# Batch pairs in the partition halves, bank-half outputs, and new queue orders in an attention kernel

## The chip, the cores and the metric

The kernel runs on one core of a Trainium2 chip. Its time is the device time of one launch in microseconds (us). Five engines work from in-order queues of their own: PE (TensorE, matrix products and transposes), DVE (VectorE), ACT (ScalarE), POOL (GpSimd) and SP (SyncE, which here only issues transfers). They meet at semaphores.

## The reference

All arithmetic is float32; B = S = 64, D = 128, 16 heads of width 8, 8 experts.

```python
q, k, v = heads(layernorm(x) @ Wq.T + bq), heads(ctx @ Wk.T + bk), heads(ctx @ Wv.T + bv)
scores = einsum('bhqd,bhkd->bhqk', q, k) / sqrt(8)
attn = softmax(scores, axis=-1)
x = x + merge(einsum('bhqk,bhkd->bhqd', attn, v)) @ Wo.T + bo
# ffn: top-2 of 8 experts on layernorm(x); an expert picked more than cap = 640
# times by the 4096 tokens is dropped as a whole (keep = counts <= cap)
x = x + sum over kept picked experts of weight * expert(layernorm(x))
```

With these inputs every expert is picked more than 640 times, so the expert part adds nothing. The kernel computes the gates, counts the picks and branches around the experts.

## The kernel before

The 64 batches go in G = 8 groups of 8 batches (512 tokens). For each group:

- DVE takes layer norm statistics (`ln1`), POOL the inverse root (`inverse_root1`), and DVE (groups 0 to 2) or POOL (later groups) the four instructions of `normalise`, which write `xn`. PE transposes it (`transpose_xn`), ACT copies it out (`copy_xnT`).
- PE projects K, Q and V (`k_proj`, `q_proj`, `v_proj`; contexts come in already transposed). ACT copies K and Q to SBUF (`copy_k`, `copy_q`).
- K and Q are each split into three bfloat16 parts whose sum is the float32 number: the high part by DVE (`hi_k`), the rest by POOL, the middle part by DVE (`mid_k`), the low part by POOL (`rests_k` holds both POOL steps). SP then sends the parts to the operand tiles `Kn` and `Qs`: six transfers of 128 KB for each, one for each of six part products, to every eighth partition (`spread_k`, `spread_q`). A head's score is so one bfloat16 product over 64 partitions (8 rows for each of the 8 dimensions). A seventh row carries the shift below.
- PE computes scores in four units a group (`scores(g, i)`, 32 products of 64x64 into the two banks of `sc`), DVE takes each row's negated maximum from a unit (`row_max`), splits the maxima into bfloat16 parts (`shift_parts`), PE transposes these (`transpose_shift`), ACT copies them and sends them into the shift row (`copy_shift`). PE then computes the scores again, transposed and shifted (`scores_t`), and ACT takes the exponential of each unit (`exps`).
- `weigh` multiplies V with the probabilities. A column of ones in V gives the sums. ACT copies the result (`copy_o`), PE transposes it (`transpose_o`), DVE divides (`quotients`), PE transposes back (`transpose_back`), ACT copies (`copy_attn`), PE multiplies with Wo, adds the residual and computes the gate logits (`mix`), ACT copies (`residual`), SP stores.
- At the end DVE finds each token's two experts (`gates`), PE counts, and DVE sets a flag (`keep_known`) which every engine reads before it ends.

All orders are written out by hand. The loop runs `scores_t` of group g beside scores of g+1 and g+2, the products of g-1, and the projections of g+3; `xn` is made for g+4. In the partition halves of a score bank lie two heads of one batch. `weigh` starts when all four exponentials of a group are there, and the first `weigh` of a group also waits for the residual of the one before. The core of POOL's loop, and the end of PE's:

```python
for g in range(G):                    # POOL
    if g + LEAD < G:                  # LEAD = 3
        rests_k(g + LEAD)
        rests_q(g + LEAD)
    if g + 4 < G:
        normalise(g + 4)
...
        transpose_xn(g + 4)           # PE, last quarter of its loop
    if g >= 1:
        transpose_back(g - 1)
    scores_t(g, 3)
    if g + 2 < G:
        scores(g + 2, 1)
    if g >= 1:
        mix(g - 1)
```

Line numbers that the profile names: L379 `xn`, L385/L387 rest and low part of K, L392/L394 of Q, L457 exponential, L486 copy of the shift, L592 to L598 statistics, L624 middle part of K, L649 maximum, L667 last split of the maxima, L674/L678 quotients, L825/L830/L841 projections of K, Q, V, L835 transposes of `xn`, L858 scores, L874 `scores_t`, L883 transposes of the shift, L896 `weigh`, L906/L914 transposes of the output, L924/L925 `mix`, L291/L302 transfers of K and Q, L703 to L707 gates, L781 the flag.

## Time and profile before

| | us |
|---|---|
| median of 3 timed runs (201.76 to 202.02) | 201.86 |
| the profiled execution, its own time | 203.33 |
| its span, first to last instruction | 201.5 |
| PE busy, of the span | 135.1 |
| ACT, DVE, POOL busy | 98.6, 97.6, 63.5 |
| mean granted TensorE clock, share of full speed | 0.813 |

Busy times are read with care: matmuls are pipelined, and a busy engine is not one at its peak. An engine's idle time costs only where the chain that ends last runs through it.

### The profile page before, as it was taken

How to read it: one execution, taken by the hardware profiler on the slowest of the kernel's cores; microseconds unless marked ns; L12 is line 12 of the kernel's file. 1: busy time of each engine (PE TensorE's matmuls, PEld its weight loads, DVE VectorE, ACT ScalarE, POOL GpSimd, SP SyncE). 2: the span in 40 equal slices, each digit the busy share in tenths (PEclk: the TensorE clock that was granted, in tenths of full speed). 3: DMA queues.
4: the chain of work that ended last, by engine and by line, in shares of the span. 5: the costliest groups of instructions: out<-in, count | busy, mean ns of one | idle time of the engine just before them, and what ended most of it. 6: DMA issues, size and time to landing. Idle time of an engine off the chain costs nothing.

```text
span 201.5 us, 8335 instructions
## 1 busy us (share of the span) xinstructions
PE 135.1 (67%) x3749; PEld 103.5 (51%) x3749; DVE 97.6 (48%) x256; ACT 98.6 (49%) x142; POOL 63.5 (31%) x68
## 2 busy tenths in 40 slices
PE   7845964158548844985397719998669869796610
PEld 7522533143435533764385619677558657575500
DVE  3588476916704680468146602575425413074260
ACT  8416750139519640953093707488164456754200
POOL 7354465462870467044704370242000000000000
PEclk9985555555975997899889985999957979999975
DMA  6809978992376057334714461315530300101010
GB/s 189 238 0 220 224 194 236 220 217 93 86 205 175 3 148 199 112 101 121 206 59 122 126 163 46 120 35 154 153 116 0 107 7 16 57 3 55 0 52 5
DMA packets 25638, 23.09 MB, mean 115 GB/s; under 512 B 2369, under 2 KB 23233, under 8 KB 25537
## 3 DMA queue, kind: packets, MB, share of 16 engines
q1 hardware_dynamic: 24848, 21.62, 39.8%
q10 hardware_dynamic: 752, 0.92, 1.5%
q8 instruction: 30, 0.49, 1.0%
q14 instruction: 8, 0.06, 0.1%
HBM read 7.33 MB, written 2.10 MB: 47 GB/s over the span
## 4 chain that ended last, share of the span: by engine, by line
PE 37%; POOL 17%; issue 14%; ACT 13%; DVE 11%; DMA 2%; SPq 1%; ACTq 1%; POOLq 0%
POOL xn L379 8%; PE o L896 6%; DVE neg_max L649 4%; PE sc L858 4%; PE o L906 4%; POOL kp L387 3%; PE st L874 3%; PE xb L835 3%; PE o L914 3%; PE o L924 3%; POOL qp L394 3%; PE xb L841 3%; PE xb L825 3%; PE xb L830 3%; ACT probs L457 3%
## 5 line engine op out<-in xcount | busy, mean ns | idle before, releaser
L649 DVE TENSOR_REDUCE neg_max<-sc 128x16 f32<-128x1024 f32 x32 | 39.2, 1226 | 54.6 <-PE sc L858 54.6
L457 ACT ACTIVATE probs<-st 128x1024 f32<-128x1024 f32 x32 | 32.9, 1030 | 21.9 <-PE st L874 17.8
L835 PE MATMUL xb<-cst,xn 128*128 128x128 f32 x32 | 7.8, 389 | 28.7 <-POOL xn L379 25.8
L896 PE MATMUL o<-probs,Vs 128*32 128x64 f32 x1024 | 19.7, 223 | 4.4 <-issue 2.9
L896 PEld LDWEIGHTS o<-probs,Vs 128*32 128x32 f32 x1024 | 16.0, 111 | 12.4 <-issue 10.5
L385 POOL TENSOR_TENSOR rest_k<-kf,kp 128x512 f32<-128x512 f32 x8 | 9.2, 1155 | 37.6 <-DVE kp L620 37.6
L835 PEld LDWEIGHTS xb<-cst,xn 128*128 128x128 f32 x32 | 5.3, 202 | 30.4 <-issue 29.1
L874 PE MATMUL st<-Qs,Kn 64*64 64x64 bf16 x1024 | 16.7, 208 | 5.9 <-issue 4.6
L858 PE MATMUL sc<-Kn,Qs 64*64 64x64 bf16 x1024 | 17.0, 214 | 5.2 <-DVE neg_max L649 4.0
L480 ACT ACTIVATE attnT<-o 128x512 f32<-128x512 f32 x8 | 4.8, 597 | 31.7 <-PE o L914 31.7
L858 PEld LDWEIGHTS sc<-Kn,Qs 64*64 64x64 bf16 x1024 | 13.5, 126 | 10.8 <-DVE neg_max L649 7.4
L874 PEld LDWEIGHTS st<-Qs,Kn 64*64 64x64 bf16 x1024 | 12.7, 120 | 12.0 <-issue 9.8
L924 PE MATMUL o<-wts,attnT 128*128 128x136 f32 x64 | 15.1, 321 | 1.4 <-ACT attnT L480 1.3
L379 POOL TENSOR_SCALAR xn<-xin,mv,r 128x128 f32<-128x128 f32 x20 | 15.9, 803 | 0.1
L830 PE MATMUL xb<-xnT,wts 128*128 128x512 f32 x16 | 11.8, 829 | 4.3 <-ACT kf L443 3.9
L674 DVE RECIPROCAL recip<-o 128x64 f32<-128x64 f32 x8 | 4.5, 558 | 21.1 <-PE o L906 21.1
L925 PE MATMUL o<-cst,xT 128*128 128x136 f32 x64 | 13.4, 294 | 0.0
L387 POOL TENSOR_TENSOR kp<-rest_k,kp 128x512 bf16<-128x512 f32 x8 | 10.2, 1276 | 10.2 <-DVE kp L624 10.2
L394 POOL TENSOR_TENSOR qp<-rest_q,qp 128x512 bf16<-128x512 f32 x7 | 8.4, 1204 | 15.2 <-DVE qp L635 15.2
L825 PE MATMUL xb<-ctx,wts 128*128 128x512 f32 x16 | 12.7, 890 | 0.1
L924 PEld LDWEIGHTS o<-wts,attnT 128*128 128x128 f32 x64 | 11.1, 215 | 2.3 <-ACT attnT L480 1.9
L906 PE MATMUL o<-cst,o_sb 128*128 128x128 f32 x64 | 10.5, 316 | 2.5 <-ACT o_sb L474 2.5
(82 smaller groups left out, 231.6 us busy)
## 6 DMA issues: line engine op xcount, KB each, us to landing
Qs<-qp SPq DMA_DIRECT2D x48, 128.0 KB
Kn<-kp SPq DMA_DIRECT2D x45, 128.0 KB, 2.9
xin<-x_nat SPq DMA_DIRECT2D x8, 256.0 KB, 4.2
ctx<-ctx_t SPq DMA_DIRECT2D x8, 256.0 KB, 4.0
xT<-x_t SPq DMA_DIRECT2D x8, 256.0 KB, 3.5
out<-x SPq DMA_DIRECT2D x8, 256.0 KB, 2.4
Qs<-zeros SPq DMA_DIRECT2D x8, 64.0 KB
Qs<-shiftT ACTq DMA_DIRECT2D x8, 64.0 KB
```

The source lines that it names most:

```text
L379: last = pool.tensor_scalar(xn[:, t, :], xin[g % RING][:, t, :], mv1[:, g, t, 0:1], r1[:, g, t:t + 1], ALU.subtract, ALU.mult)
L387: pool.tensor_tensor(kp[g % 2][:, 2, :], rest_k[:, :], kp[g % 2][:, 1, :], ALU.subtract).then_inc(k_parts, 1)
L457: act.activation(probs[g % 2][:, 2 * i:2 * i + 2, :].rearrange("p s n -> p (s n)"), st[:, :], ACT.Exp, scale=SCALE).then_inc(exp_done, 1)
L649: dve.tensor_reduce(dst, sc[:, :].rearrange("q (r b k) -> q r b k", r=2, k=S), AX.X, ALU.max, negate=True).then_inc(max_done, 1)
L825: pe.matmul(xb[0][:, :], wts[:, W_K:W_K + D], ctxs[g][:, :], start=True, stop=True).then_inc(k_mm, 1)
L830: pe.matmul(xb[0][:, :], wts[:, W_Q:W_Q + D], xnT[:, :], start=True, stop=True).then_inc(q_mm, 1)
L835: last = pe.transpose(xb[1][:, t * P:(t + 1) * P], xn[:, t, :], ident)
L858: last = pe.matmul(sc[64 * c:64 * c + 64, r * GT + b * S:r * GT + (b + 1) * S], Qs[slot][rows, 2 * i + c, cols], Kn[slot][rows, 2 * i + c, ...
L874: last = pe.matmul(st[64 * c:64 * c + 64, r * GT + b * S:r * GT + (b + 1) * S], Kn[slot][rows, 2 * i + c, cols], Qs[slot][rows, 2 * i + c, ...
L896: last = pe.matmul(o2[32 * j:32 * j + 32, q * GT + b * S:q * GT + (b + 1) * S], Vs[g % 2][:, PAIRS * b + ORDER[s], :], probs[g % 2][:, s, ...
L906: last = pe.transpose(o2[:, (2 * t + q) * P:(2 * t + q + 1) * P], o_sb[:, q, t * P:(t + 1) * P], ident)
L924: pe.matmul(dst, attnT[:, t * P:(t + 1) * P], rhs_attn, start=True, stop=False)
```

## The change

- The partition halves of a score bank hold two batches of one head instead of two heads of one batch. Batches are placed anew in x and in the output (`PLACE`, on the host), and the weights' head order follows.
- V of a group is four matmuls of 128x128 instead of sixteen of 64 output rows; the shift has four transposes of 64 columns instead of eight of 32, and its copy is 64x512 instead of 32x1024.
- `weigh(g, i)` needs exponential i alone. Everything from `weigh` to `residual` works on a bank half of four batches (`out_bank(g, n)`): `copy_o`, `transpose_o`, `quotients`, `transpose_back`, `copy_attn`, `mix` and `residual` come twice a group, each at half the size. The last group uses the banks of `sc` in place of those of `o2`.
- The six product rows, 0 to 5 of each eight, become 0, 4, 1, 5, 2, 6, and the shift's row 6 becomes 3. In the first group ACT sends three of K's and now also three of Q's transfers.
- The maxima of group 0 are taken in bank halves (`scores_half`, `max_half`).
- All orders change: POOL's loop has `normalise(g + 4)` first, then Q, then K; statistics, loads, fills and exponentials move. SP sends Q before K, and waits for the last stores after the flag. ACT sends the shift (`send_shift`) later than it copies it.
- The count covers the first seven groups; only if it leaves an expert under the cap is the eighth counted too.

The core of the diff, by queue (the branch that computes experts changes too; it isn't taken):

```diff
+ROWS = [0, 4, 1, 5, 2, 6]
+SHIFT_ROW = 3
...
+PLACE = [4 * (b // 4) + 2 * (b % 2) + b // 2 % 2 for b in range(GB)]
...
+        def out_bank(g, n):
+
+            both = sc if g == G - 1 else o2
+            return both[:, n * GT:(n + 1) * GT]
...
@@ SP
             load_x(0)
+            load_wqk()
             load_ctx(0)
+            load_consts()
             load_x(1)
             load_ctx(1)
+            load_w()
+            load_x(2)
+            load_ident()
+            load_ctx(2)
+            load_x(3)
             clear_shift(0)
+            load_xt(0)
+            clear_shift(1)
+            load_x(4)
+            load_xt(1)
             spread_k(0)
             spread_q(0)
             spread_k(1)
+            load_ctx(3)
             spread_q(1)
...
+            for g in range(0, 8):
+                if 2 <= g < 7:
+                    load_xt(g + 1)
+                if g < 5:
+                    clear_shift(g + 3)
                 if g >= 2:
                     store(g - 2)
+                if g < 5:
+                    spread_q(g + 3)
+                    spread_k(g + 3)
...
@@ POOL
+            rest_of_k(2)
+            low_k(2)
             normalise(3)
+            rest_of_q(2)
+            low_q(2)
             inverse_root1(4)
+            for g in range(0, 8):
+                if g < 4:
                     normalise(g + 4)
+                if g < 5:
+                    rest_of_q(g + 3)
+                    low_q(g + 3)
+                    rest_of_k(g + 3)
+                    low_k(g + 3)
+                if g < 3:
                     inverse_root1(g + 5)
...
@@ ACT
+            for g in range(1, 5):
+                copy_k(g + 3)
                 exps(g, 0)
+                copy_o(g - 1, 0)
+                copy_o(g - 1, 1)
+                copy_q(g + 3)
                 exps(g, 1)
+                copy_shift(g + 1)
                 exps(g, 2)
+                copy_attn(g - 1, 0)
+                copy_v(g)
+                copy_attn(g - 1, 1)
+                send_shift(g + 1)
+                residual(g - 1, 0)
+                residual(g - 1, 1)
+                if g < 4:
+                    copy_xnT(g + 4)
                 exps(g, 3)
...
@@ DVE
+            ln1(3)
+            mid_k(1)
             normalise(2)
             hi_q(1)
+            ln1(4)
+            mid_q(1)
+            max_half(0)
+            max_half(1)
             hi_k(2)
+            max_half(2)
+            max_half(3)
             mid_k(2)
+            max_half(4)
...
+            for g in range(1, 5):
+                row_max(g + 1, 2)
+                row_max(g + 1, 3)
+                shift_parts(g + 1)
+                quotients(g - 1, 0)
+                bias_x(g)
+                hi_q(g + 3)
+                quotients(g - 1, 1)
+                row_max(g + 2, 0)
+                mid_q(g + 3)
+                hi_k(g + 3)
+                row_max(g + 2, 1)
+                if g < 3:
                     ln1(g + 5)
+                mid_k(g + 3)
...
+            links = gates(range(0, GATE_SPLIT), 0)
+            quotients(7, 0)
+            quotients(7, 1)
+            links = gates(range(GATE_SPLIT, G - 1), links)
+            count()
...
@@ PE
+                for pair in range(BP):
+                    cols = slice(pair * P, (pair + 1) * P)
+                    last = pe.matmul(xb[0][:, cols], ctxs[g][:, cols], wts[:, W_V:W_V + D], start=True, stop=True)
...
+            def weigh(g, i):
+                pe.wait_ge(exp_done, UNITS * g + i + 1)
+                if i == 0:
                     pe.wait_ge(v_done, g + 1)
+                    if g == G - 1:
+                        pe.wait_ge(max_done, 2 * UNITS * G)
+                    elif g >= 1:
                         pe.wait_ge(x1_done, 2 * g)
...
+            for g in range(1, 5):
+                scores(g + 1, 2)
+                weigh(g - 1, 0)
+                weigh(g - 1, 1)
+                pe.wait_ge(v_done, g)
+                k_proj(g + 3)
                 scores_t(g, 0)
+                scores(g + 1, 3)
+                weigh(g - 1, 2)
+                weigh(g - 1, 3)
+                pe.wait_ge(k_copied, g + 4)
+                q_proj(g + 3)
+                transpose_o(g - 1, 0)
                 scores_t(g, 1)
+                pe.wait_ge(xnT_done, g + 4)
+                transpose_shift(g + 1)
+                transpose_o(g - 1, 1)
+                transpose_back(g - 1, 0)
                 scores_t(g, 2)
+                scores(g + 2, 0)
+                pe.wait_ge(q_copied, g + 4)
                 v_proj(g)
+                transpose_back(g - 1, 1)
+                scores_t(g, 3)
+                scores(g + 2, 1)
+                mix(g - 1, 0)
+                mix(g - 1, 1)
+                if g < 4:
                     pe.wait_ge(shift_copied, g + 2)
                     transpose_xn(g + 4)
```

## Rows read from the trace of the kernel before

**Rows 1.** The page's slices of 5 us: granted TensorE clock in tenths.

```profile
PEclk9985555555975997899889985999957979999975
```

**Rows 2.** Busy time by stage (stretch, us, busy us of each engine, clock, DMA share, GB/s).

```profile
61.50:81.20 19.70, 13.21 (x424) 9.59 (x414) 8.98 (x25) 10.60 (x14) 8.89 (x9) 0.85 0.47 133
...
126.50:139.50 13.00, 12.70 (x461) 9.62 (x460) 8.83 (x16) 9.33 (x15) 4.87 (x4) 1.00 0.39 113
139.50:156.80 17.30, 13.02 (x457) 11.25 (x459) 7.39 (x12) 8.17 (x15) 0.00 (x0) 0.80 0.30 84
...
184.90:201.50 16.60, 4.38 (x31) 3.28 (x29) 4.90 (x19) 2.54 (x6) 0.00 (x0) 0.79 0.06 18
```

**Rows 3.** The chain of waits in group 2 of the loop (start us, us, what).

```profile
86.81 1.24 DVE neg_max L649
...
89.34 1.27 POOL kp L387
...
94.42 1.15 POOL qp L394
95.57 3.19 POOL xn L379 x4
98.90 1.09 PE xb L835 x4
```

**Rows 4.** Timeline of the head (start us, us, engine, line, operation, [idle before]).

```profile
33.41 0.23 DVE L667 TENSOR_TENSOR neg_parts<-neg_rest,neg_parts 128x64 bf16<-128x64 f32 x1
...
38.13 1.01 POOL L372 TENSOR_TENSOR r<-var,power 128x4 f32<-128x4 f32 x1 [2.92 <-DVE var L598]
...
39.24 3.14 POOL L379 TENSOR_SCALAR xn<-xin,mv,r 128x128 f32<-128x128 f32 x4
...
43.55 0.64 PE L874 MATMUL st<-Qs,Kn 64*64 64x64 bf16 x32
```

**Rows 5.** Timeline of PE's matmuls in group 5.

```profile
140.90 1.10 PE L896 MATMUL o<-probs,Vs 128*32 128x64 f32 x63 [0.33 <-issue]
...
142.89 0.21 PE L874 MATMUL st<-Qs,Kn 64*64 64x64 bf16 x1
144.90 0.44 PE L874 MATMUL st<-Qs,Kn 64*64 64x64 bf16 x31 [1.80 <-issue]
...
149.25 0.32 PE L874 MATMUL st<-Qs,Kn 64*64 64x64 bf16 x8 [1.71 <-issue]
```

**Rows 6.** Groups of instructions by line and shape (busy us, mean ns | idle before).

```profile
L649 DVE TENSOR_REDUCE neg_max<-sc 128x16 f32<-128x1024 f32 x32 | 39.2, 1226 | 54.6 <-PE sc L858 54.6
L457 ACT ACTIVATE probs<-st 128x1024 f32<-128x1024 f32 x32 | 32.9, 1030 | 21.9 <-PE st L874 17.8 <-ACT shiftT L486 4.1
...
L486 ACT ACTIVATE shiftT<-xb 32x1024 bf16<-32x1024 bf16 x8 | 8.0, 1000 | 5.2 <-PE xb L883 5.2
...
L592 DVE BATCH_NORM_STATS2 stats<-xin 128x6 f32<-128x128 f32 x32 | 6.9, 279 | 2.8 <-DMA xin<-x_nat 2.8
...
L624 DVE CAST kp<-rest_k 128x512 bf16<-128x512 f32 x8 | 3.4, 419 | 0.7 <-POOL rest_k L385 0.7
```

**Rows 7.** One line's instructions: SP's transfers of K's products (issue ns).

```profile
L291 SPq DMA_DIRECT2D Kn<-kp x45: 537/604/1857, 14.3 to 137.6; - x45
...
DMA to landing us min/median/max: 2.3/2.9/4.6
```

**Rows 8.** Timeline of the end: first gate instruction, and the flag.

```profile
192.35 0.22 DVE L703 TENSOR_REDUCE top<-logits 128x8 f32<-128x64 f32 x1 [3.83 <-ACT x L501]
...
196.75 0.15 DVE L781 CAST any_keep_i<-any_keep 128x1 int32<-128x1 f32 x1
```

**Rows 9.** Timeline of the head: POOL and DVE side by side.

```profile
13.03 1.27 POOL L387 TENSOR_TENSOR kp<-rest_k,kp 128x512 bf16<-128x512 f32 x1 [1.26 <-DVE kp L624]
...
13.32 1.53 DVE L640 TENSOR_TENSOR rest_q<-qf,qp 128x512 f32<-128x512 f32 x1
...
15.34 0.69 DVE L643 TENSOR_TENSOR qp<-rest_q,qp 128x512 bf16<-128x512 f32 x1
```

More of the change, by code:

```diff
@@ new lines, in operands_landed, with scores @@
+            def operands_landed(g):
+                slot, use = ring(g, RING)
+                pe.wait_ge(k_in[slot], K_SPREAD * use)
+                pe.wait_ge(q_in[slot], Q_SPREAD * use)
+            def scores(g, i):
+                if i == 0:
+                    operands_landed(g)
+                pe.wait_ge(max_done, 2 * (UNITS * g + i))
+                for p in (2 * i, 2 * i + 1):
+                    for rows, out_rows, at, q_cols, k_cols in tiles(p):
+                        last = pe.matmul(sc[out_rows, at], Qs[g % RING][rows, p, q_cols], Kn[g % RING][rows, p, k_cols],
+                                         start=True, stop=True)
+                last.then_inc(s_mm, 2)
@@ L861, in scores, with scores_half @@
+            def scores_half(h):
+                if h == 0:
+                    operands_landed(0)
+                if h >= 2:
+                    pe.wait_ge(max_done, h - 1)
+                for p in (h // 2 * 2, h // 2 * 2 + 1):
+                    for rows, out_rows, at, q_cols, k_cols in tiles(p, (h % 2,)):
+                        last = pe.matmul(sc[out_rows, at], Qs[0][rows, p, q_cols], Kn[0][rows, p, k_cols],
+                                         start=True, stop=True)
                 last.then_inc(s_mm, 1)
@@ new lines, in mix @@
+            def mix(g, n):
+                pe.wait_ge(attn_copied, 2 * g + n + 1)
+                if n == 0:
+                    pe.wait_ge(xt_biased, g + 1)
+                if g == 0 and n == 0:
+                    pe.wait_ge(setup_dve, 5)
+                for c in range(2):
+                    cols = slice((2 * n + c) * P, (2 * n + c + 1) * P)
+                    dst = out_bank(g, n)[:, c * DX:(c + 1) * DX]
+                    pe.matmul(dst, attnT[:, cols], rhs_attn, start=True, stop=False)
+                    last = pe.matmul(dst, xT[g % XT_RING][:, cols], rhs_x, start=False, stop=True)
+                last.then_inc(mix_mm, 1)
@@ new lines, in _ @@
+            pe.wait_ge(q_copied, 3)
+            k_proj(3)
+            scores(1, 2)
+            scores_t(0, 0)
+            scores(1, 3)
+            scores_t(0, 1)
+            pe.wait_ge(k_copied, 4)
+            q_proj(3)
+            scores_t(0, 2)
+            scores(2, 0)
+            pe.wait_ge(xnT_done, 4)
+            transpose_shift(1)
+            pe.wait_ge(q_copied, 4)
+            v_proj(0)
+            scores(2, 1)
+            pe.wait_ge(shift_copied, 2)
+            transpose_xn(4)
@@ L1024, in _ @@
-            pe.matmul(st_half[0][:, 0:G * NT * E], onesb[:, :], picked[:, :], start=True, stop=True).then_inc(count_mm, 1)
+            scores(6, 2)
+            weigh(4, 0)
+            weigh(4, 1)
+            weigh(4, 2)
+            weigh(4, 3)
+            scores_t(5, 0)
+            transpose_o(4, 0)
+            transpose_o(4, 1)
+            scores(6, 3)
+            scores_t(5, 1)
+            transpose_back(4, 0)
+            pe.wait_ge(v_done, 5)
+            v_proj(5)
+            mix(4, 0)
@@ new lines, in _ @@
+            transpose_back(4, 1)
+            scores_t(5, 2)
+            scores(7, 0)
+            mix(4, 1)
+            scores(7, 1)
+            pe.wait_ge(shift_copied, 6)
+            transpose_shift(6)
+            scores_t(5, 3)
+            weigh(5, 0)
+            weigh(5, 1)
+            weigh(5, 2)
+            weigh(5, 3)
+            pe.wait_ge(v_done, 6)
+            v_proj(6)
+            transpose_o(5, 0)
+            transpose_o(5, 1)
+            scores_t(6, 0)
+            scores(7, 2)
@@ new lines, in _ @@
+            transpose_back(5, 0)
+            transpose_back(5, 1)
+            scores_t(6, 1)
+            scores(7, 3)
+            mix(5, 0)
+            scores_t(6, 2)
+            mix(5, 1)
+            pe.wait_ge(shift_copied, 7)
+            transpose_shift(7)
+            scores_t(6, 3)
+            pe.wait_ge(v_done, 7)
+            v_proj(7)
+            weigh(6, 0)
+            weigh(6, 1)
+            weigh(6, 2)
+            weigh(6, 3)
+            scores_t(7, 0)
+            transpose_o(6, 0)
@@ new lines, in _ @@
+            scores_t(7, 1)
+            weigh(7, 0)
+            transpose_back(6, 0)
+            transpose_o(6, 1)
+            scores_t(7, 2)
+            mix(6, 0)
+            transpose_back(6, 1)
+            weigh(7, 1)
+            scores_t(7, 3)
+            mix(6, 1)
+            weigh(7, 2)
+            weigh(7, 3)
+            transpose_o(7, 0)
+            transpose_o(7, 1)
+            transpose_back(7, 0)
+            transpose_back(7, 1)
+            mix(7, 0)
+            mix(7, 1)
```

788 lines of the change are left out of this document (401 added, 387 removed).

## The prediction

> **What bounds the kernel now.** I read the slices of the page first, then the busy time by stage, then the chain of waits, and the timeline only where the chain stops. The slices show a TensorE clock that stands at its 1.2 GHz level (a 5 in the row) from about 15 to 50 us, where PE had little to do, and near 2.4 GHz later [rows 1]. The busy time by stage says how the stages differ [rows 2]. Group 1 of the main loop (from 61.5 us) takes 19.7 us with PE busy for 13.2 of them, and groups 2 and 3 are like it. The stretch from 126.5 to 139.5 us does a whole group of work, projections included, in 13.0 us: PE is busy for 12.70 at a granted clock of 1.00. That is what a group costs when PE sets the pace. From 139.5 the projections are gone and a group still takes 17.3 us.
>
> The chain of waits says what fills the other 7 us of a 20 us group [rows 3]: a score maximum on DVE, the low part of K on POOL, the low part of Q five microseconds later, and only then the four `xn` instructions, because POOL has them last in its queue. PE's queue has `transpose_xn` in front of the last `scores_t` and the `mix`, so PE stands still until POOL is through, and the next group's maxima, from which DVE comes to K and Q, start late again. It is a ring through four in-order queues.
>
> The head has the same shape [rows 4]. The maxima of group 0 are done and split at 33.64 us, but the first `scores_t` begins at 43.55: it stands in PE's queue behind the transposes of group 3, whose `xn` POOL starts only at 39.24, after a root at 38.13 that waited 2.92 us for statistics queued on DVE behind six maxima.
>
> PE has a limit of its own [rows 5]. After the gap that ends at 140.90 there are 63 + 32 + 32 + 1 matmuls, each with its weight load, that is 256 instructions; then PE stops inside a `scores_t`, with nothing to wait for, and goes on at 144.90. The next stop ends at 149.25. So 256 instructions take 4.0 and 4.35 us here, though PE ran the first of these stretches in 2.2 us. I read the stops as instruction supply.
>
> **The change by stage. Head and group 0 (before: to 61.5 us).** Statistics of groups 3 and 4 move in front of the maxima, `xn` of group 3 goes before Q of group 2 on POOL, and group 0's maxima are taken in bank halves, so that PE fills one half while DVE reduces the other. A whole reduction is 1.23 us [rows 6]; eight halves at half of it are 4.9 us, without the ping-pong between PE and DVE. I put the split maxima at 31.8 instead of 33.64. What is late next is the shift: four transposes (0.6), a copy of 64x512 (nearest: the 32x1024 copy at 1.00 [rows 6]; half as many elements per partition, 0.6), then the transfer, which no row times; the K products land in 2.3 to 4.6 us, median 2.9 [rows 7]. That gives 36.5, and PE is then still in `k_proj(3)` and a scores unit, so the first `scores_t` starts at about 38 (36.5 to 41). Group 0 then runs without the POOL ring: ACT's queue holds four exponentials at 1.03 [rows 6], one fill, Q's copy, the shift's copy and issue, and V's copies, some 9 us with small waits. The loop starts at 47 to 48; I add 1 us because DVE and POOL stretch each other in the head (below). 61.5 becomes 48.5: **-13.0** (bounds -16 and -6). Loads that move in front of the first products fill a slot of idle DMA and cost nothing; if they still run at 14 us, the first products land 2 us late, which the upper bound holds.
>
> **Main loop, groups 1 to 4 (before: 61.5 to 139.5, 78.0 us).** POOL does `xn(g+4)` first; `transpose_xn(g+4)` is PE's last entry, some 6 us after. PE: 12.70 [rows 2], plus 0.6 for `transpose_xn` (not in that stretch; 1.09 at the low clock [rows 3]), less about 0.3 for four shift transposes instead of eight; V by four matmuls instead of sixteen has the same columns and I count it at nothing (0 to -0.1). That is 13.0 to 13.3. The supply: 921 instructions in that stretch, less 48 for V and 8 for the shift, plus 8 for `xn`, are 873 or 3.4 blocks of 256; at 3.6 us (that stretch's own rate) to 4.35 us a block, 12.3 to 14.8, at 4.0 us 13.6. ACT was busy for 9.33 of that stretch and DVE for 8.83 [rows 2]; with `copy_xnT`, statistics, and copies and quotients in halves, each with its fixed part, I count 11 to 12 and 11, both under PE. ACT's last exponential now stands behind the residual and `copy_xnT`, and `scores_t(g+1,0)` waits for it, with four matmul groups behind it on PE; it is done 1.8 us into the next group and wanted at 2.5. Work that was hidden comes near the path now: K. DVE takes `hi_k` only after `row_max(g+2,0)`, then `row_max(g+2,1)`, for two groups statistics, then `mid_k`; POOL's low part; SP's six issues behind Q's six; the landing; and `scores(g+3,0)`, behind which `v_proj`, `transpose_back`, two score units and the `mix` stand on PE. From one `scores(.,0)` to the next: maxima 1.23 twice, casts 0.42 three times, statistics 4 x 0.28 and 0.4 of small ones [rows 6], POOL 1.27 [rows 3], issues 6 x 0.60, landing 2.9 [rows 7], and about 0.5 of waits, 13.5 us; with SP's queue still in Q's issues, which now come first, 14.3. The new product rows change only where a transfer lands; I count them at nothing (0 to -0.6, the landing at its shortest). So PE's 13.3, the supply's 13.6 and K's 13.5 to 14.3 lie within a microsecond of each other. I take 14.5 a group, and 1 us once, because a clearing of V stands on ACT ahead of group 1: 59.0. SP has `store(g-2)` ahead of the products, but its residual ended in the group before, so nothing waits behind it. **-19.0** (bounds: 12.7 a group, -27; K at its slowest, below, -3).
>
> **Last three groups up to the last `weigh` (before: 139.5 to 184.9, 45.4 us).** `weigh(g,i)` now needs one exponential instead of four, outputs go by bank halves, and the last group writes to the score banks, so it doesn't wait for the residual. The matmuls left are 1204 with their loads, 9.4 blocks; at 4.0 us 37.6, plus about 4 where exponentials pace PE: 41.5. **-3.9** (bounds -9, the matmuls' own time, and 0).
>
> **End (before: 184.9 to 201.5, 16.6 us).** There the order is copy, transposes, quotients, back, mix, residual, then gates from 192.35, a count, and a flag at 196.9, with 4.6 us behind it [rows 8]. The count now covers seven groups, so the gates of group 6 follow the quotients of group 7 and don't wait for its mix and residual: 2.8 to the quotients (an estimate: two half copies, four transposes and one half's quotients), 4.7 for gates and count (before 4.6 [rows 8]), 4.6 behind the flag, 12.1; SP's waits for the stores move behind the flag, and the last store is done by then. **-4.5** (bounds -5.5 and -3).
>
> Sum: 13.0 + 19.0 + 3.9 + 4.5 = 40.4; the span 201.5 becomes 161.1. The profiled execution took 203.33, 1.83 more than its span, and the median of the timed runs 201.86 is 0.36 above that span. I give the time as a median: 161.1 + 0.4 = 161.5 us.
>
> **Where the skill speaks.** Rows first: while POOL ran an instruction of 1.27 us from 13.03, a DVE subtraction of two SBUF operands that began at 13.32 took 1.53, and nearly the same form without POOL beside it 0.69 [rows 9]. The Trainium skill, SBUF — State Buffer (SBUF: two separate sides), says that DVE and GpSimd share a port pair, held for a whole instruction by whichever starts first, and that a DVE instruction with two SBUF inputs needs it; the trace agrees. It speaks against `xn` first on POOL, since `shift_parts` would fall into it; by it the sum would be some 6 us higher (next part).
>
> For the supply the rows show stops of 1.8 us. The Trainium skill, Runtime: NRT & Kernel Launch (Instruction fetch mechanics), says that instructions come in blocks of 256 and that crossing a block is mostly hidden. The block is what the rows show; the hiding isn't. By it the time would be that of the second rival.
>
> **Rivals.**
> - Port: three two-operand instructions of `shift_parts` meet `xn` at about 5 us into the loop and wait up to 0.8 us each (four `xn` in 3.19 [rows 3]); PE needs the split maxima 0.9 us later, so it loses 1.5 of 2.4. Four groups: +6, **167.5**. For it: [rows 9]. Against: the operands are 64 elements. Chance 0.15.
> - Supply hidden: loop 13.3, tail 37 (the matmuls' 34 plus 3): 4.8 + 4.5 less, **152**. For it: 126.5 to 139.5 ran without long stops. Against: [rows 5]. Chance 0.13.
> - K's ring sets the pace: with one issue of Q's six and one of K's at 1.86 instead of 0.60, and the landing at 4.6 [rows 7], 14.3 becomes 18.5 us, and four groups give +16: **177.5**. It decides from 14.5 us on. Against: those are single worst cases. Chance 0.14.
> - The change doesn't do what it says: another queue ring of 20 us replaces POOL's, and only tail and end gain: **193**. Against: I find no wait with that sum. Chance 0.05.
> - Slower: the stops make PE idle and its clock is granted at 1.2 GHz through loop and tail, as it is in the head [rows 1]. Doubling 12.70 bounds it at 25.4 a group; matmuls that wait for issue don't double, so 22: 48.5 + 88 + 57 + 13, **207**. It is slower than before once a group exceeds about 20.5. Against: about 0.8 to 1.00 was granted in the stages from 61.5 on [rows 2]. Chance 0.05.
>
> **Numbers.** The forecast has 0.48, with 155 to 168 as its own range. For 8 in 10 the range takes in the hidden supply and K's ring: 152 to 180. Only the last two rivals end at or above the old time, or near it. About 0.2% is what a measurement of this kernel can tell from no change: faster 0.93, within it 0.02, slower 0.05.
>
> **What would show it.** First `scores_t` near 38 us; `xn` of POOL done some 5 us before its transposes; loop groups of 14 to 15 us with PE busy over 12.5 of them; stops inside matmul rows of 1 to 2 us; no gates between the last residual and the flag but those of group 6, which run beside the mix. It would be wrong if PE waited in each group for `k_in` at `scores(.,0)` or for `neg_parts`, or if the clock in the loop were below 0.8.

## The result, and the profile after

The changed kernel takes 161.26 us, median of four runs (160.57 to 163.59), beside 201.94 us for the kernel before on the same chip; the ratio is 0.80 with a 95% interval of 0.792 to 0.808. The forecast was 161.5. The profiled execution took 161.77 us with a span of 159.9. Medians here are over all timed executions of a kernel; ratios leave out those more than 1.5% above its fastest.

The sum came out within a quarter of a microsecond of the median, but its terms did not. In the view of busy time by stage of the changed kernel a group ends where its successor's third scores unit begins (stretch, us, busy us and instructions of PE, weight loads, DVE, ACT, POOL, then clock, DMA share, GB/s):

```profile
47.88:67.36 19.48, 14.82 (x432) 11.51 (x432) 11.30 (x28) 12.02 (x21) 10.14 (x10) 0.82 0.48 132
67.36:80.67 13.31, 12.72 (x435) 9.99 (x434) 10.88 (x27) 10.15 (x19) 8.94 (x9) 1.00 0.67 193
80.67:96.42 15.75, 12.83 (x433) 10.02 (x432) 9.89 (x22) 10.13 (x19) 9.37 (x10) 1.00 0.62 172
96.42:110.85 14.43, 12.30 (x429) 9.45 (x428) 9.15 (x16) 9.70 (x17) 4.00 (x4) 1.00 0.54 147
110.85:151.15 40.30, 33.54 (x1205) 28.95 (x1204) 19.85 (x42) 25.87 (x48) 1.40 (x2) 0.92 0.29 79
151.15:159.90 8.75, 4.15 (x29) 3.24 (x29) 4.67 (x21) 2.61 (x8) 0.00 (x0) 1.00 0.21 63
```

| stage | before | forecast | after | change: forecast, measured |
|---|---|---|---|---|
| head and group 0 | 61.5 | 48.5 | 47.9 | -13.0, -13.6 |
| groups 1 to 4 | 78.0 | 59.0 | 63.0 | -19.0, -15.0 |
| to the last `weigh` | 45.4 | 41.5 | 40.3 | -3.9, -5.1 |
| end | 16.6 | 12.1 | 8.8 | -4.5, -7.8 |
| span | 201.5 | 161.1 | 159.9 | -40.4, -41.6 |

The loop gave 4.0 us less than forecast, the end 3.3 and the tail 1.2 more. Groups 1 to 4 took 19.5, 13.3, 15.8 and 14.4 us where I had put 14.5 for each. What PE waited for (engine, tile, line, releaser: us in total, times, longest) says why. First the longest line of the kernel before, then the changed kernel's:

```profile
PE xb L835 <- POOL xn L379: 25.8, 5, 5.2
```

```profile
PE sc L1032 <- DMA Kn<-kp: 8.6, 4, 4.2
PE sc L1032 <- DVE neg_max L766: 3.2, 6, 1.0
PE st L1058 <- issue: 2.8, 2, 1.6
PE sc L1032 <- issue: 2.1, 3, 1.0
```

The five waits for POOL's `xn`, the ring in [rows 3], are gone from this list. In their place PE waits four times at `scores(.,0)` (L1032) for K's product rows. The chain of waits around the longest of them, in group 1 (start us, us, what):

```profile
46.54 1.17 POOL qp L430
...
48.32 1.37 SPq L316
...
51.67 2.19 SPq L316
...
53.96 0.54 SPq L303
...
57.13 3.63 DMA Kn<-kp
...
60.80 0.64 PE sc L1032 x25
```

SyncE issues Q's six transfers (L316) and only then K's six (L303). The six of Q took from 47.73 to 53.86 us, 6.1 in place of the 3.6 that six times 0.60 make [rows 7], because one took 1.37 and one 2.19 us. The timeline of the same stretch shows that K's low part was there before K's turn came, and next to it POOL's `xn` and two subtractions of `shift_parts` on DVE:

```profile
50.11 1.15 POOL L419 TENSOR_TENSOR kp<-rest_k,kp 128x512 bf16<-128x512 f32 x1 [0.54 <-DVE kp L730]
...
52.35 3.13 POOL L407 TENSOR_SCALAR xn<-xin,mv,r 128x128 f32<-128x128 f32 x4
...
53.62 0.44 DVE L789 TENSOR_TENSOR neg_parts<-neg_max,neg_parts 128x64 bf16<-128x64 f32 x1
54.10 0.56 DVE L790 TENSOR_TENSOR neg_parts<-neg_rest,neg_parts 128x64 bf16<-128x64 f32 x1
```

K was ready at 51.26 and first issued at 53.96. `xn` was done at 55.48, and its transposes began at 66.83, so POOL has 11 us to spare there. The wait of 4.2 us, from 56.6 to 60.8 us, has a second price, in the page's slices of 4 us:

```profile
PEclk9977995555599975899999999999998699996999
```

The slice from 60 us has a granted clock of 0.5, the 1.2 GHz level; the clock fell at 58.2, during the wait, and rose at 65.0. The stage has 0.82, and PE needed 14.8 us of busy time for what took it 12.7 in the next group.

PE's own stops are there too. In the timeline of PE in group 3, a scores unit breaks off 21 matmuls in, with nothing to wait for:

```profile
83.40 0.35 PE L1032 MATMUL sc<-Kn,Qs 64*64 64x64 bf16 x21
84.79 0.28 PE L1032 MATMUL sc<-Kn,Qs 64*64 64x64 bf16 x11 [1.04 <-issue]
```

In the timeline of the end, the first gate of group 6 and the flag stand at

```profile
153.79 0.18 DVE L824 TENSOR_REDUCE top<-logits 128x4 f32<-128x32 f32 x1
...
157.71 0.15 DVE L841 CAST any_keep_i<-any_keep 128x1 int32<-128x1 f32 x1
```

where before they stood at 192.35 and 196.75 of 201.5 [rows 8]. The gates run beside the mix, as the prediction had it; behind the flag 2.0 us are left, not 4.6. What stands there is the branch around the experts on PE's queue, first in the kernel before, then in the changed one (duration in ns: least, median, longest):

```profile
L1027 PEldq COMPARE_BRANCH  x1: 3351/3351/3351, 197.8 to 197.8; - x1
```
```profile
L1297 PEldq COMPARE_BRANCH  x1: 243/243/243, 159.0 to 159.0; - x1
```

### The profile page after: what moved, and what is told of

Read it like the earlier page. It is cut to its first block, busy times and chain, and to the rows that moved or that the text cites. A ratio compares the mean times of both kernels' runs of the same rounds, so it can differ in the third digit from the quotient of the medians.

```text
span 159.9 us, 8044 instructions
## 1 busy us (share of the span) xinstructions
PE 126.0 (79%) x3553; PEld 97.5 (61%) x3553; DVE 100.5 (63%) x268; ACT 98.2 (61%) x158; POOL 63.5 (40%) x68
## 3 DMA queue, kind: packets, MB, share of 16 engines
q1 hardware_dynamic: 24416, 21.23, 47.7%
## 4 chain that ended last, share of the span: by engine, by line
PE 38%; SPq 17%; DVE 15%; DMA 12%; issue 9%; POOL 5%; ACT 2%; ACTq 1%; DVEq 0%; POOLq 0%
SPq L316 9%; SPq L303 6%; PE o L1084 6%; DMA Kn<-kp 5%; PE xb L996 5%; PE sc L1032 4%; DMA Qs<-qp 4%; DVE neg_max L766 4%; PE xb L1011 3%; PE st L1058 3%; DMA xin<-x_nat 3%; PE o L1111 2%; PE xb L992 2%; POOL qp L430 2%; PE xb L1003 2%
## 5 line engine op out<-in xcount | busy, mean ns | idle before, releaser
L766 DVE TENSOR_REDUCE neg_max<-sc 128x16 f32<-128x1024 f32 x28 | 34.2, 1222 | 24.4 <-PE sc L1032 23.9
L1032 PE MATMUL sc<-Kn,Qs 64*64 64x64 bf16 x896 | 14.5, 208 | 14.8 <-DMA Kn<-kp 8.6
L1032 PEld LDWEIGHTS sc<-Kn,Qs 64*64 64x64 bf16 x896 | 11.2, 120 | 19.1 <-DMA Kn<-kp 9.1
L1058 PEld LDWEIGHTS st<-Qs,Kn 64*64 64x64 bf16 x1024 | 12.1, 116 | 12.4 <-issue 8.5
L1084 PE MATMUL o<-probs,Vs 128*32 128x64 f32 x896 | 15.7, 226 | 0.8 <-issue 0.6
L518 ACT ACTIVATE Vs<-xb 64x512 f32<-64x512 f32 x16 | 9.4, 590 | 9.9 <-PE xb L1011 9.8
L426 POOL TENSOR_TENSOR rest_q<-qf,qp 128x512 f32<-128x512 f32 x7 | 8.1, 1154 | 18.6 <-DVE qp L737 18.6
L797 DVE RECIPROCAL recip<-o 128x32 f32<-128x32 f32 x14 | 4.9, 353 | 16.6 <-PE o L1092 16.6
L1111 PE MATMUL o<-wts,attnT 128*128 128x136 f32 x56 | 12.3, 302 | 0.0
L1112 PE MATMUL o<-cst,xT 128*128 128x136 f32 x56 | 11.1, 279 | 0.0
L494 ACT ACTIVATE kf<-xb,wts 128x512 f32<-128x512 f32 x8 | 5.5, 686 | 8.0 <-PE xb L992 8.0
L992 PE MATMUL xb<-ctx,wts 128*128 128x512 f32 x16 | 10.1, 717 | 0.3 <-DMA ctx<-ctx_t 0.2
L526 ACT ACTIVATE o_sb<-o 128x512 f32<-128x512 f32 x14 | 7.7, 597 | 4.3 <-PE o L1084 4.2
L400 POOL TENSOR_TENSOR r<-var,power 128x4 f32<-128x4 f32 x8 | 8.7, 1094 | 3.4 <-DVE var L703 3.4
```

Source lines behind the costliest of these rows:

```text
L766: dve.tensor_reduce(neg_max[:, :, 2 * i:2 * i + 2, :].rearrange("q r l b -> q r (l b)"), sc[:, :].rearrange("q (r m k) -> q r m k", r=2, k ...
L992: pe.matmul(xb[0][:, :], wts[:, W_K:W_K + D], ctxs[g][:, :], start=True, stop=True).then_inc(k_mm, 1)
L1032: last = pe.matmul(sc[out_rows, at], Qs[g % RING][rows, p, q_cols], Kn[g % RING][rows, p, k_cols], start=True, stop=True)
L1058: last = pe.matmul(st[out_rows, at], Kn[slot][rows, p, k_cols], Qs[slot][rows, p, q_cols], start=True, stop=True)
L1084: last = pe.matmul(dst, Vs[g % 2][:, pair * H + 4 * i + j, :], probs[g % 2][:, i, at:at + S], start=True, stop=True)
L1111: pe.matmul(dst, attnT[:, cols], rhs_attn, start=True, stop=False)
```

## The experiments

All times are medians of three or more runs; "span" is that of one profiled execution. The kernel before took 201.8 to 203.9 us on the chips of these runs. A table of the stages of every run stands at the end of this section.

### One order alone: `xn` on POOL

**Undone in the changed kernel.**

```diff
-                if g < 4:
-                    normalise(g + 4)
                 rest_of_q(g + 3)
...
+                if g < 4:
+                    normalise(g + 4)
```

> The changed kernel with one order undone: in its loop POOL normalises group g+4 last, behind the residues of Q and K, as the kernel before did; the pairing, the bank halves and all other orders stay. Theory 1 (xn first on POOL is the main gain of the loop): xn comes some 6 us later in each group, the transpose of xn waits for POOL again in groups 1 to 3, each of these grows from about 14.5 towards 20 us, and the kernel takes 175 to 185 us. Theory 2 (the other orders and the shorter POOL work carry the gain, and POOL would have time for either order): 160 to 165 us, with no wait of a transpose for POOL above 1 us.

180.33 us; ratio to before 0.90 (0.888 to 0.912); span 178.6. PE's waits have POOL back in four places (before: 25.8 us in five):

```profile
PE xb L1003 <- POOL xn L407: 24.4, 4, 8.2
```

The first theory. Three of the groups take 19.8 to 20.8 us, and K's waits fall from 8.6 to 0.8 us, since K has time to land while PE waits for `xn`.

**Done alone in the kernel before.**

```diff
+                if g + 4 < G:
+                    normalise(g + 4)
                 rest_of_k(g + LEAD)
...
-                if g + 4 < G:
-                    normalise(g + 4)
```

> The kernel before with one order of the change alone: in its loop POOL normalises group g+4 first. Theory 1 (the order alone breaks the ring of waits from POOL's xn through K and Q back to POOL): the groups of the loop fall from 19.5 to about 14.5 us, and the kernel takes 178 to 184 us. Theory 2 (the residues of Q and K come as much later as xn comes earlier, and the wait moves to them): 190 to 201 us, with TensorE waiting for the K transfers at the scores in place of xn.

180.17 us; ratio 0.897 (0.888 to 0.906); span 179.2. Of five waits for `xn`, 25.8 us in sum, one is left:

```profile
PE xb L835 <- POOL xn L379: 5.2, 1, 5.2
```

The first theory again, from the other side: moving two lines is worth 22.3 us of span, over half of the whole change. The two together say more. With this order alone, the stretch from the loop's start to the last `weigh` (56.94 to 160.44) takes 103.5 us; in the changed kernel (47.88 to 151.15) it takes 103.3. So all that the change does beyond `xn` shows in the head and the end only: in loop and tail together it was taken back (loop 61.0 us with the order alone, 63.0 in the changed kernel; tail 42.5 and 40.3). With the order alone no wait for K's rows stands in PE's list: that kernel still sends K ahead of Q, and the change turned the two round.

### What took it back: K's transfers

**K ahead of Q everywhere.**

```diff
-                    spread_q(g + 3)
                     spread_k(g + 3)
+                    spread_q(g + 3)
...
+                hi_k(g + 3)
                 row_max(g + 1, 3)
                 shift_parts(g + 1)
+                mid_k(g + 3)
...
```

On POOL K's residue goes ahead of Q's in the same way, and on DVE in the head too.

> The changed kernel with K's split into three terms and K's transfers put ahead of Q's, on VectorE, on GpSimd and in SyncE's list, in the head and in the loop. Theory 1 (the K transfers set the pace of most groups): the four waits of TensorE for K rows at the first scores of a group, 8.6 us in sum, vanish, the loop's second group falls from 19.5 to about 15 us, and the kernel takes 152 to 155 us. Theory 2 (another limit stands just behind the K transfers: TensorE's own instructions, or Q's rows, which come later instead): 158 to 163 us, with waits for Q's rows or pauses inside TensorE's rows in place of those for K.

157.75 us (155.27 to 158.67), 3.5 below the changed kernel's 161.26 (160.57 to 163.59); span 155.3. In PE's waits the line for K's rows is gone:

```profile
PE st L1058 <- issue: 4.8, 5, 1.6
PE sc L1032 <- issue: 3.7, 5, 1.4
...
PE sc L1032 <- DMA Qs<-qp: 1.1, 1, 1.1
...
PE o L1084 <- issue: 1.4, 2, 0.9
```

Between the two theories, nearer to the second in time. K's 8.6 us went to zero and the first loop group from 19.5 to 14.9, as the first said. But the gain in span is 4.6 us, since the stops with nothing to wait for grew from 6.8 to 11.8 us over the kernel (8.5 in the second execution of the changed kernel, below). Loop and tail take 98.0 us at a clock of 0.98:

```profile
48.58:146.60 98.02, 84.28 (x2928) 67.81 (x2928) 61.97 (x129) 67.66 (x121) 31.56 (x32) 0.98 0.48 131
```

**Five of K's six transfers left out from group 3 on.**

```diff
-                    if g or n >= BY_ACT:
+                    if (1 <= g < 3) or (g == 0 and n >= BY_ACT) or (g >= 3 and n == 0):
```

> The changed kernel in which, from group 3 on, only the first of the six transfers of K's product rows is issued; it leaves out five of K's six product rows for groups 3 to 7 (the rows of older groups stand there). SyncE has five issues of some 0.6 to 1.8 us fewer in each group, and K's first row lands 3 to 4 us earlier. Theory 1 (the K transfers set the pace): the 8.6 us of TensorE's waits for K rows go, and the kernel takes 151 to 155 us. Theory 2 (TensorE's own instructions set it): less than 3 us are gained, 158 to 162 us.

153.44 us; ratio 0.769 (0.759 to 0.779); span 149.9. The first theory: no line of PE's waits names `Kn`, and loop and tail take 93.5 us. It leaves out part of the work, so it is not a bound for K's order alone: 25 transfers of 128 KB are missing as well.

**The changed kernel once more.**

> The changed kernel once more, on the same chip as the three others, to see how far the waits for K's rows differ between two executions of one program. Theory 1 (the waits come from the order of the queues): three or four waits for K's rows again, 6 to 10 us in sum, 160 to 163 us. Theory 2 (they were a chance of that execution): less than 4 us of them, and 156 to 159 us.

161.94 us (159.1 to 163.49); span 159.9. The first theory:

```profile
PE sc L1032 <- DMA Kn<-kp: 7.5, 3, 3.4
```

How long they are differs (2.7 in group 1, 3.4 in group 3, 1.4 in group 4; in the first execution 4.2, 1.2 and 1.7, and 1.6 in the tail), and so the loop took 65.7 us here and 63.0 in the first execution. The waits come from the order of the queues, and their size goes with how long SyncE's issues take: in the six executions with these orders and no work put under the wait, the one in group 1 was 2.7 us where Q's and K's sets took 9.4 us together and 4.3 us where they took 11.1; twelve issues of 0.60 are 7.2.

**Work put under the wait.**

```diff
+                pe.wait_ge(max_done, 2 * (UNITS * g + i))
+                if i == 0 and g >= 3:
+                    for _ in range(64):
+                        pe.matmul(sc[0:32, 0:8], onesb[:, 0:32], onesb[:, 0:8], start=True, stop=True)
                 if i == 0:
                     operands_landed(g)
```

> The changed kernel with 64 small matmuls of 8 columns, whose result is not used, put ahead of the wait for the K rows at the first scores of groups 3 to 7. Theory 1 (in the groups in which TensorE waits for K rows the time is free): the waits of 4.2, 1.2, 1.7 and 1.6 us shrink, only the last groups grow, and the kernel takes 161 to 164 us. Theory 2 (TensorE's instructions, 128 more in each of five groups, some 2 us each by 4.0 us for 256, set the pace): 169 to 172 us.

168.85 us; ratio 0.835 (0.826 to 0.844); span 167.0. By time it lies between the two, but the stages divide it. The loop, with four of the five insertions and some 1.8 us of PE's work in each, takes 66.2 us, where five executions with the changed kernel's queue orders (two of it, and three below) took 63.0 to 66.2, on average 65.0; K's waits fell to 1.9 us. There the work was nearly free, as the first theory has it. The tail, with one insertion, takes 43.7 in place of 38.4 to 40.4.

PE's stops keep their place in the count of its instructions. In the changed kernel, with K first and with one K transfer, the stop shown above falls on the same matmul (11 of a scores unit left over) and comes after 3223 of PE's matmuls and loads, counted from the start. Here one comes after 3479, on the same matmul with two insertions, 256 instructions, ahead of it; and the next after 3989, with a third insertion ahead, on another:

```profile
86.89 0.28 PE L1035 MATMUL sc<-Kn,Qs 64*64 64x64 bf16 x11 [1.00 <-issue]
...
93.71 0.71 PE L1011 MATMUL xb<-wts,ctx 128*128 128x128 f32 x4
95.99 0.71 PE L1011 MATMUL xb<-wts,ctx 128*128 128x128 f32 x4 [1.57 <-issue]
```

### What stands behind K: TensorE itself

The same 64 matmuls, and instead of them three long ones, both in the kernel with K first.

> The kernel with K first, with 64 small matmuls of 8 columns more (128 instructions, some 1.8 us of TensorE's busy time) at the first scores of each of groups 3 to 7; their result is not used. Theory 1 (with K first, TensorE's instructions set the pace): some 2 us a group, 155.3 us of span becomes 164 to 167 us, with stops inside rows that move to other matmuls. Theory 2 (what is left is waits for operands, under which the matmuls go free): less than 4 us more.

```diff
                 if i == 0 and g >= 3:
-                    for _ in range(64):
-                        pe.matmul(sc[0:32, 0:8], onesb[:, 0:32], onesb[:, 0:8], start=True, stop=True)
+                    for _ in range(3):
+                        pe.matmul(sc[:, 0:512], wts[:, 0:P], wts[:, 0:512], start=True, stop=True)
```

> The kernel with K first, with 3 long matmuls of 512 columns in fp32 more (6 instructions, some 1.65 us of TensorE's busy time) at the first scores of each of groups 3 to 7; their result is not used. Theory 1 (the supply of instructions is what stops TensorE, so busy time of few instructions goes into the stops): 1 to 4 us more than the kernel with K first. Theory 2 (TensorE's busy time itself sets the pace): as much as the 64 small matmuls add, some 8 us.

169.39 us (span 165.5, +10.2) and 167.14 us (span 164.7, +9.4). In the view by stage, the sums over the loop of the two kernels, small ones first:

```profile
sum 65.29, PE 59.64 PEld 47.84 DVE 43.73 ACT 41.32 POOL 31.72; mean PE 14.91 PEld 11.96 DVE 10.93 ACT 10.33 POOL 7.93
```
```profile
sum 66.76, PE 61.64 PEld 43.63 DVE 44.06 ACT 41.42 POOL 31.64; mean PE 15.41 PEld 10.91 DVE 11.01 ACT 10.36 POOL 7.91
```

With K first alone the loop's sum was 58.3 us with PE busy for 51.6. The small ones add 8.1 us of PE's busy time and 7.0 of time; in the changed kernel the same insertions cost the loop about 1 us. So with K first PE sets the pace: the first run's first theory. The second run was to tell supply from busy time, and its time doesn't: a long fp32 matmul is carried out in two pieces of 0.59 us each, and three of them take 2.84 us together, not the 1.65 that I had planned (10.1 us more of PE's busy time over the loop, 8.5 of time). By its number the second theory holds, but part of the added work did go into the stops, in both runs: over the loop they sum to 6.2 us with K first, 3.0 with the small matmuls and 3.3 with the long ones. New waits for `neg_parts` (3.1 and 2.7 us in sum over the kernel, 0.6 with K first alone) blur both.

What the stops are, the place of one shows. With the long matmuls, which put 12 matmuls and 12 loads ahead of it and much busy time, it still comes after 3223 instructions, and so 12 matmuls earlier in the unit, behind 9 in place of 21:

```profile
85.12 0.26 PE L1035 MATMUL sc<-Kn,Qs 64*64 64x64 bf16 x9
85.84 0.38 PE L1035 MATMUL sc<-Kn,Qs 64*64 64x64 bf16 x23 [0.46 <-issue]
```

The traces also time each packet of the DMA queue that fetches instructions, in the changed kernel's page

```profile
q8 instruction: 28, 0.46, 1.3%
```

that is 28 packets of 16 KB for PE's 7106 matmuls and loads (30 for the 7746 with 64 more). From 45 us on, all 112 stops of 0.3 us and more in the fourteen kernels end 1.2 to 1.6 us after such a packet has landed. So the stops are waits for the next block of PE's instructions. They are one part of what a group costs with K first, 1.6 of 14.6 us; 12.9 are PE's busy time.

### Smaller parts

**Rows in sequence:** `ROWS = [0, 1, 2, 3, 4, 5]`, `SHIFT_ROW = 6` in place of `[0, 4, 1, 5, 2, 6]` and 3.

> The changed kernel with the six product rows on partition blocks in sequence (0 to 5, the shift on 6), not alternating (0, 4, 1, 5, 2, 6, the shift on 3). Theory 1 (the alternation serves the transfers): the K transfers land up to 0.6 us later in each group, and as TensorE waits for them in four groups, the kernel is up to 2.4 us slower, 162 to 164 us. Theory 2 (the place of the rows makes no difference to landing or matmul): within 0.5 us of the changed kernel.

163.77 us; ratio 0.808 (0.799 to 0.816), beside 0.80 for the changed kernel; the intervals overlap, so the time alone decides nothing at half a microsecond. The landing does, in the view of SyncE's K transfers (2.4/3.0/4.2 in the changed kernel):

```profile
DMA to landing us min/median/max: 2.3/3.0/4.3
```

The second theory: alternation over eight rows doesn't change the landing.

**Gates and count over all eight groups at the end:**

```diff
-            links = gates(range(GATE_SPLIT, G - 1), links)
+            links = gates(range(GATE_SPLIT, G), links)
```

The count's columns follow.

> The changed kernel with the gates and the count of kept experts taken over all eight groups at the end, as before, in place of the first seven ahead of the end and the last by itself. Theory 1 (the early gates are hidden beside the mix): the part behind the last weigh grows from 8.75 us by 2 to 3.5 us, and the kernel takes 163.3 to 165 us. Theory 2 (the last group's gates are as long as all of them, as they are set by the number of instructions): within 0.7 us of the changed kernel.

166.08 us; ratio 0.815 (0.806 to 0.825), a microsecond above the first theory's range; in the profiled execution the loop is 3.2 us longer too. The end grows from 8.75 to 11.95 us, the first theory:

```profile
153.25:165.20 11.95, 4.16 (x30) 3.24 (x29) 5.16 (x21) 2.62 (x8) 0.00 (x0) 0.90 0.15 46
```

**Whole maxima in group 0:** four `row_max(0, .)` and `scores(0, .)` in place of eight halves.

> The changed kernel with the maxima of group 0 taken over whole units, not over bank halves. Theory 1 (the halves bring VectorE's first maximum forward, and the head hangs on it): the first scores_t comes 1.5 to 2 us later than at 38.9 us, and the kernel takes 162.8 to 163.5 us. Theory 2 (the K and Q products or their transfers end last in the head): within 0.5 us of the changed kernel.

161.91 us; ratio 0.795 (0.786 to 0.804). The first `scores_t` comes at 39.31 in place of 38.88, the second theory. The timelines show why the halves bring so little. Whole, the first and the last reduction of group 0:

```profile
24.74 1.23 DVE L766 TENSOR_REDUCE neg_max<-sc 128x16 f32<-128x1024 f32 x1 [1.94 <-PE sc L1028]
...
31.40 1.23 DVE L766 TENSOR_REDUCE neg_max<-sc 128x16 f32<-128x1024 f32 x1 [0.82 <-PE sc L1028]
```

and in halves, in the changed kernel:

```profile
24.79 1.29 DVE L773 TENSOR_REDUCE neg_max<-sc 128x8 f32<-128x512 f32 x2 [1.90 <-PE sc L1044]
...
29.48 2.71 DVE L773 TENSOR_REDUCE neg_max<-sc 128x8 f32<-128x512 f32 x4 [1.20 <-PE sc L1044]
```

From the first to the last it is 7.9 us whole and 7.4 in halves: DVE still waits for PE, which has projections between the units.

**The first `weigh` waits for all four exponentials** (not in the last group):

```diff
-                pe.wait_ge(exp_done, UNITS * g + i + 1)
+                pe.wait_ge(exp_done, UNITS * g + (UNITS if g < G - 1 else i + 1))
```

> The changed kernel in which the first weigh of every group but the last waits for all four exponentials of the group, as it did before, in place of its own. Theory 1 (the finer wait carries part of the tail's gain): the stretch to the last weigh grows by about 2 us in groups 4 to 6, and the kernel takes 163 to 165 us. Theory 2 (TensorE catches up with its supply in such a wait): within 0.7 us of the changed kernel.

165.09 us beside 161.94 for the changed kernel on the same chip; span 162.5 beside 159.9. A new line heads PE's waits:

```profile
PE o L1084 <- ACT probs L508: 7.8, 7, 1.2
```

The wait is there, and most of its 7.8 us were caught up. The median is the first theory's, but what is left is not clear of the spread: the loop and the tail are some 1 us longer each than in the run beside it, the tail lies within the 38.4 to 40.4 us of the other executions with these orders, and the ratio (0.809, 0.801 to 0.817) overlaps the changed kernel's.

Stages of all profiled executions in us (to the loop, groups 1 to 4, to the last `weigh`, end; read off the starts of the same instructions):

| kernel | head | loop | tail | end | span |
|---|---|---|---|---|---|
| before | 61.5 | 78.0 | 45.4 | 16.6 | 201.5 |
| before, `xn` first | 56.9 | 61.0 | 42.5 | 18.8 | 179.2 |
| changed | 47.9 | 63.0 | 40.3 | 8.8 | 159.9 |
| changed, once more | 47.1 | 65.7 | 38.4 | 8.7 | 159.9 |
| `xn` last | 56.0 | 74.7 | 39.2 | 8.7 | 178.6 |
| K first | 48.6 | 58.3 | 39.8 | 8.7 | 155.3 |
| one K transfer | 47.7 | 56.4 | 37.1 | 8.8 | 149.9 |
| rows in sequence | 48.4 | 64.1 | 40.4 | 8.7 | 161.6 |
| count over eight | 47.2 | 66.2 | 39.9 | 12.0 | 165.2 |
| whole maxima | 48.3 | 66.1 | 40.4 | 8.5 | 163.3 |
| 64 more | 48.5 | 66.2 | 43.7 | 8.7 | 167.0 |
| K first, 64 more | 49.6 | 65.3 | 41.9 | 8.7 | 165.5 |
| K first, 3 long | 49.1 | 66.8 | 40.1 | 8.7 | 164.7 |
| all four exponentials | 47.7 | 66.8 | 39.4 | 8.7 | 162.5 |

## Why the prediction was right

**The ring through POOL: right, and it is the main thing.** Both runs on `xn` show it, 22.3 us when it is put first alone and 18.7 when it is put last again. The reading that found it was the chain of waits in one group [rows 3]. The size of the groups was misread: the first stretch of [rows 2] ends at a `mix`, 2.6 us before the third scores unit of the next group,

```profile
83.80 0.44 PE L858 MATMUL sc<-Kn,Qs 64*64 64x64 bf16 x32
```

and cut there, groups 1 to 3 took 22.3, 20.5 and 22.5 us, not some 19.7. The sum of 78.0 doesn't depend on it.

**Head: right in sum, wrong in one term.** 61.5 became 47.9 (forecast 48.5), the first `scores_t` came at 38.88 (38). But I had the split maxima at 31.8 us from eight halves of 4.9 us in all, "without the ping-pong between PE and DVE"; the ping-pong stayed, the first to last half took 7.4 us and the parts were done at 33.68, as late as before. It did no harm because, as the prediction also said, PE is still in `k_proj(3)` and a scores unit then: the first `scores_t` starts with no idle time before it. Which edit brought that first `scores_t` forward, by 4.7 us, was not tried by itself; it isn't the loop's `xn` order, since it comes at 38.82 with `xn` last and at 43.95 with `xn` first alone.

**Loop: the right list of limits, the wrong one taken as harmless.** The step that failed is the term "issues 6 x 0.60" in K's ring, which I put at 13.5 to 14.3 us and let end beside PE's 13.3 and the supply's 13.6. Where K did not wait, in group 2, PE's 13.3 was met. In the three groups with a wait, the sets of six took 4.1 to 6.1 us, and Q's set stands ahead of K's, so the ring is longer than 14.5 us there, and the loop took 63.0 and 65.7 us, not 59.0. The long issues in these sets are those that meet a fetch of PE's instructions (last section). The rival "K's ring sets the pace" had the mechanism and gave 18.5 us a group, too much: only single groups came to about that (19.5 at worst). That K's transfers set the pace is shown by K first (waits 8.6 to 0), and by the 64 matmuls that cost about 1 us in this loop and 7.0 us in the loop with K first.

**Supply: right in size and in its mechanism.** With K out of the way the four groups take 14.6 us on average; 866 instructions are 3.4 blocks of 256, so 4.3 us a block, inside the 3.6 to 4.35 of the prediction. The stops keep their place in the count of instructions when work is added, and end behind the packets that bring them. The Trainium skill, Runtime: NRT & Kernel Launch (Instruction fetch mechanics), has the crossing of a block mostly hidden; here, with K first, PE's stops sum to 11.8 us of 155.3.

**Port: wrong in its cause.** `shift_parts` did grow, from 0.85 us (first start to last end) to 1.46, and to 1.60 beside `xn`, but mostly not because of POOL. Its third and fourth instructions take 0.44 us at their fastest in all eight groups, also in groups 6 and 7, when POOL has no work, and also in the kernel with `xn` last; before, they took 0.22 at the same shape. At most 0.1 us of the one at 54.10 can be POOL's, and 0.2 us of a cast beside `xn` in group 3:

```profile
71.96 0.48 DVE L787 CAST neg_parts<-neg_max 128x64 bf16<-128x64 f32 x1
...
118.68 0.31 DVE L787 CAST neg_parts<-neg_max 128x64 bf16<-128x64 f32 x1
```

The rule of the Trainium skill, SBUF — State Buffer (SBUF: two separate sides), that such DVE instructions share a port with GpSimd, so cost at most 0.2 us a group here, not the 1.5 of the rival. With 512 elements the price is there: the subtraction that took 1.53 us beside one of the same size on POOL [rows 9] took 0.69 in the changed kernel, where POOL has only a root of 128x4 beside it:

```profile
14.42 0.69 DVE L745 TENSOR_TENSOR rest_q<-qf,qp 128x512 f32<-128x512 f32 x1
```

What differs in `shift_parts` is that `neg_part(n)` is now a permuted view, whose innermost step goes across the pairs; that this is what makes them longer was not tried.

**Tail: right in size, its parts not shown.** 40.3 and 38.4 us (forecast 41.5). The forecast gave the gain to the finer wait of `weigh`, the bank halves and the score banks. But with `xn` first alone the tail is already 42.5, and undoing the finer wait moves it by no more than executions differ.

**End: mis-sized.** 2.8 to the quotients was 2.7 (151.15 to 153.88), the gates and the count ran as foreseen to the flag at 157.86 (4.0 in place of 4.7), and counting seven groups is worth 3.2 us. Behind the flag I kept 4.6 us, and that is the term that was off: it is 1.8 to 2.0 in every kernel with the change and 4.6 in the two without it. The difference is PE's branch, 3.35 and 3.37 us in the two, 0.23 to 0.36 in the twelve. During the long ones a packet of instructions is fetched (198.78 to 199.67 us before), and the branch ends 1.5 us after it; no short one has a packet during it. The change also rewrote the code that is branched around, from eight experts written out to a loop over pairs; that this is what spares the fetch was not tried. SyncE's waits for the stores, which moved behind the flag, had held up nothing: before, the last store landed at 194.65 us, ahead of the flag.

So the time was met by luck in part: the loop took 4.0 us more than forecast, head, tail and end together 5.1 less, and the two nearly cancelled.

## What to carry to other kernels

When a queue's order is a ring, look for what stands last in it and is wanted first elsewhere: here moving two lines gave half of a 40 us change. Then lay the next limits side by side before taking any of them for hidden, and price an issue queue by its slow issues as well as by its median: of two tensors that go through one queue, the one that is waited for goes first (K first: 157.75 us in place of 161.26). Test a suspected wait by putting work under it: what is free there and costs its full time once the wait is removed was paced by it.

## What the runs showed of the hardware

- Of six DMA issues in a row on SyncE, most take 0.53 to 0.61 us, and in most sets of the changed kernel's loop one or two take 0.8 us and more (the longest 2.19 among Q's, 2.26 among K's in its second execution). The long ones are those that meet a fetch of instructions: of the 163 issues of K and Q above 0.75 us in the fourteen kernels, 159 end 0.2 to 0.4 us after a packet of q8 that landed during them; of the 1078 shorter ones a packet lands in 20. Which holds up the other was not tried.
- PE's stops with nothing to wait for come at whole steps of some 254 (252 to 256) in the count of its matmuls and loads, and end 1.2 to 1.6 us after a 16 KB packet of instructions has landed.
- A branch on PE took 3.35 us where instructions were fetched during it and 0.24 where none were.
- During one wait of 4.2 us the clock fell to the 1.2 GHz level and stood there for 6.8 us; with K first, no slice of the loop falls below 0.9.
- The same DVE subtraction, 128x64 into bf16, took 0.22 us before and 0.44 after, in every group.
- A 128x512 matmul in fp32 stands in the trace as two pieces of 0.59 us.
